# Decoder block on one core: the order of transposes, evictions and a normalisation at the head of the loop's turn

### What does this kernel compute?

```python
x = x + self_attention(layernorm(x), Wk, Wq, Wv)               # causal, one head of 256
x = x + cross_attention(layernorm(x), ctx, mask, Wq, ..., bo)  # 16 heads of 16, 77 keys
x = x + ffn(layernorm(x), router_w, router_bias, sw1, sw3, sw2, ew1, ew2)
```

### Which lines change?

Three orders change, all at the head of the loop's turn, and no instruction is added or taken away. On TensorE and ScalarE the third group of tile 0's transposes, with its high-part eviction, goes ahead of the transposes of the next pair's rows. On VectorE the normalisation of the next pair's rows goes behind the first low-part eviction, the first softmax sum of tile 1 goes behind the second, and the third low-part eviction goes ahead of the rows' evictions.

```diff
 # ScalarE
             with act.Fori(0, PAIRS - 1) as i:
                 probs_hi(i, 0, 0)
                 probs_hi(i, 0, 1)
+                probs_hi(i, 0, 2)
                 transposed_hi(2 * i + 2, 0)
                 transposed_hi(2 * i + 2, 1)
-                probs_hi(i, 0, 2)
                 mixed_hi(i + 1, 0)
...
 # VectorE
             with dve.Fori(0, PAIRS - 1) as i:
+                probs_lo(i, 0, 0)
                 norm_apply_ahead(i + 1)
-                probs_lo(i, 0, 0)
                 probs_lo(i, 0, 1)
+                sums(i, 1, 0)
+                probs_lo(i, 0, 2)
                 transposed_lo(2 * i + 2, 0)
                 transposed_lo(2 * i + 2, 1)
-                sums(i, 1, 0)
                 sums(i, 1, 1)
                 mixed_lo(i + 1, 0)
-                probs_lo(i, 0, 2)
                 mixed_lo(i + 1, 1)
...
 # TensorE
                 transpose_probs(i, 0, 0)
                 transpose_probs(i, 0, 1)
                 scores(i, 2, 1)
+                transpose_probs(i, 0, 2)
                 transpose_x1(i + 1, 0)
                 transpose_x1(i + 1, 1)
-                transpose_probs(i, 0, 2)
                 mixed(i + 1, 0)
```

### Where does the old version spend its time?

The page is one execution under the profiler, slowest core; times in us unless marked ns, Lnnn a source line. Parts: engine busy times, 40 slices in busy tenths (PEclk is TensorE's granted clock), DMA queues, the critical chain, the costliest instruction groups (busy, mean ns, idle before and its releaser), DMA issues.

```text
span 462.3 us, 8170 instructions
## 1 busy us (share of the span) xinstructions
PE 390.1 (84%) x2616; PEld 347.6 (75%) x2616; DVE 330.0 (71%) x777; ACT 177.5 (38%) x330; POOL 165.7 (36%) x152
## 2 busy tenths in 40 slices
PE   5799658969698787969647799988899999999996
PEld 4587447958587686858537788876799999998885
DVE  1657896997789787997978568656565555676665
ACT  3173223443353433533324324353344444443421
POOL 2082562135023522125423540574710004440760
PEclk9999889999999899999979669798899999999999
DMA  8820438920200101010420005124434446743451
GB/s 239 258 81 17 78 52 255 308 26 12 25 3 9 19 9 19 0 19 9 113 85 0 1 0 181 69 106 159 138 119 140 141 146 175 215 152 118 144 149 45
DMA packets 63104, 44.33 MB, mean 96 GB/s; under 512 B 30067, under 2 KB 59875, under 8 KB 63075
## 3 DMA queue, kind: packets, MB, share of 16 engines
q1 hardware_dynamic: 60003, 35.55, 27.5%
q0 software_dynamic: 3072, 8.39, 5.8%
HBM read 22.48 MB, written 20.19 MB: 92 GB/s over the span
## 4 chain that ended last, share of the span: by engine, by line
PE 51%; DVE 28%; issue 7%; POOL 5%; ACT 4%; DMA 2%; DVEq 1%; SPq 1%; POOLq 0%; ACTq 0%
PE psS L292 7%; PE psS L294 6%; PE psS L293 6%; DVE c_neg_max L1157 4%; DVE c_exp L1165 4%; PE psO L292 3%; PE psO L294 3%; PE psO L293 3%; PE psM L292 3%; DVE c_probT_lo L862 3%; PE psM L294 2%; PE psM L293 2%; POOL qT_lo L474 2%; DMA ctx_raw<-in_ctx 2%; DVE c_sum L1172 2%
## 5 line engine op out<-in xcount | busy, mean ns | idle before, releaser
L481 POOL TENSOR_TENSOR c_prob<-c_exp,c_inv 128x616 f32<-128x616 f32 x32 | 42.3, 1372 | 107.3 <-DVE c_inv L1174 97.6
L533 POOL DMA_INDIRECT y_back<-ys_dram,slot_i x32 | 31.9, 997 | 80.5 <-DMA ys_dram<-y_rows 63.7
L1560 PE MATMUL psE<-ident,c_prob 128*128 128x128 f32 x160 | 27.8, 291 | 23.1 <-DVE c_probT_lo L862 23.1
L862 DVE TENSOR_TENSOR c_probT_lo<-psE,c_probT_hi 128x512 fp32r<-128x512 f32 (+1 forms) x48 | 28.6, 595 | 20.2 <-ACT c_probT_hi L563 19.5
L1560 PEld LDWEIGHTS psE<-ident,c_prob 128*128 128x128 f32 x160 | 19.2, 147 | 27.0 <-DVE c_probT_lo L862 17.4
L522 POOL DMA_INDIRECT xs_dram<-xn,slot_i x32 | 31.6, 986 | 21.7 <-DVE slot_i L1045 12.5
L630 ACT ACTIVATE c_exp<-c_exp 128x616 f32<-128x616 f32 x32 | 22.6, 717 | 39.2 <-DVE c_exp L1165 39.2
L563 ACT ACTIVATE c_probT_hi<-psE 128x512 fp32r<-128x512 f32 (+1 forms) x48 | 25.2, 525 | 32.3 <-PE psE L1560 32.0
L862 DVE TENSOR_TENSOR hT_lo<-psS,hT_hi 128x512 fp32r<-128x512 f32 x24 | 16.6, 691 | 26.0 <-ACT hT_hi L563 26.0
L292 PE MATMUL psS<-e_w_hi,xsT_lo 128*128 x96 | 29.8, 310 | 2.9 <-DVE xsT_lo L862 2.6
L1165 DVE TENSOR_TENSOR c_exp<-psS,c_neg_max 128x308 f32<-128x308 f32 x64 | 27.7, 474 | 3.4
(11 more groups left out here) (264 smaller groups left out, 1357.1 us busy)
## 6 DMA issues: line engine op xcount, KB each, us to landing
xs_dram<-xn SPq DMA_DIRECT2D x2, 3072.0 KB, 15.6
xs_rows<-xs_dram SPq DMA_DIRECT2D x24, 256.0 KB, 3.0
ys_dram<-y_rows SPq DMA_DIRECT2D x24, 256.0 KB, 2.2
e_w_lo<-in_L_ffn_ew SPq DMA_DIRECT2D x16, 256.0 KB, 4.5
x<-in_x SPq DMA_DIRECT2D x1, 1536.0 KB, 9.0
s_raw<-in_L_ffn_sw SPq DMA_DIRECT2D x3, 512.0 KB, 9.7
out_x<-x SPq DMA_DIRECT2D x3, 512.0 KB, 3.3
vb<-v_dram SPq DMA_DIRECT2D x64, 20.0 KB, 2.2
```

Source lines behind the costliest of these rows:

```text
L481: g.tensor_tensor(c_prob[:, f, 0:KEYS, :].rearrange("p k h -> p h k"), c_exp[:, f, :, :], rep(c_inv[:, f, :], 2, [P, HT, KEYS]), ALU.mult) ...
L533: g.indirect_dma_start(out=y_back[:, t % ROWS_BACK, k, :], out_offset=None, in_=ys_dram[h], in_offset=bass.IndirectOffsetOnAxis(ap=slot_i[ ...
L862: return d.tensor_tensor(out, in0, in1, ALU.subtract)
L1560: last = t_.transpose(psE[:, (g - 4 * n) * P:(g - 4 * n + 1) * P], c_prob[:, f, c * KROWS:(c + 1) * KROWS, :].rearrange("p k h -> p (k h)" ...
```

### How long did it take before?

| | before |
|---|---|
| device time, median of 3 runs | 466.09 us (463.41 to 467.78) |
| the profiled execution: time, span | 464.0 us, 462.3 us |
| mean granted TensorE clock | 0.948 |
| TensorE busy | 390.1 us (84% of the span) |
| VectorE busy | 330.0 us (71%) |
| ScalarE busy | 177.5 us (38%) |
| GpSimd busy | 165.7 us (36%) |
| chain that ended last, by engine | PE 51%, DVE 28%, issue 7%, POOL 5%, ACT 4% |

### What was expected?

At the head of the turn a chain through VectorE, ScalarE and TensorE, waiting on one accumulator bank, was taken as the bound; 3 x 0.65 = 1.95 us less about 0.4 gave +1.5 us, 467.6 us, range 464.5 to 470.5.

### Did it help?

Run time went up by 0.8%.

| | before | after |
|---|---|---|
| device time, median of 17 runs each, in turn on the same chip | 464.44 us (460.08 to 467.80) | 467.97 us (464.12 to 474.47) |
| ratio after / before | | 1.008, 95% interval 1.0049 to 1.0112 |
| the profiled execution: time, span | 464.0 us, 462.3 us | 465.72 us, 464.0 us |
| mean granted TensorE clock | 0.948 | 0.943 |
| TensorE, VectorE, ScalarE, GpSimd busy | 390.1, 330.0, 177.5, 165.7 us | 391.0, 330.4, 177.6, 165.8 us |

The kernel became slower by 0.8%: 3.7 us (2.3 to 5.2) by the ratio, 3.5 us between the medians. The engines do the same work; the difference is waiting and, in part, TensorE's clock. The ratios here leave out executions that lie well above a kernel's fastest; since times scatter by 2 to 3% with the clock, the medians of all runs stand beside them.

A forecast was written before the change was run, and what follows sets the result against it.

The forecast's parts named there:

- The normalisation's move is free: VectorE, head of turn: 1.38 us of normalisation just fit the 1.38 us idle behind the first low-part eviction; about free.
- The rows start 0.7 us late, and the mixing product with them: TensorE: third group waits until about 123.8, rows begin near 124.1, 0.7 us late; mixing product moves by 0.6 to 0.7.
- the sum: Whole loop: 3 turns x 0.65 = 1.95 us, less about 0.4 us in the first turn, gives +1.5 us.
- The softmax sum, moved ahead, buys nothing: VectorE: tile 1's first sum was hidden under the mixing product, so its earlier place buys nothing.
- The first turn gives back 0.4 us: First turn, where no projection precedes: may give back about 0.4 us of the loss.
- The way to a faster end: Third eviction leaves the mixing evictions, first sum 2 us sooner; tile 1's transposes earlier return 0.4 to 0.7 us a turn: 464.5 us.

The follow-up runs named there:

- changed kernel's second trace: The changed kernel with no edit, timed and traced again beside the kernel before: medians 468.05 against 462.04 us, ratio 1.0105 (1.0042 to 1.0168).

### Why the prediction had the direction and the mechanism, and less than half of the size

The measured outcome: 464.44 to 467.97 us, ratio 1.008 (1.0049 to 1.0112), 3.7 us slower; 1.5 us slower (467.6 us) was forecast. That 467.6 lies so near to 467.97 us is luck: the forecast started from 466.09 us, the median of three runs, which is 1.65 us above the median of 17. The main cause is the third group of tile 0's probability transposes. Put ahead of the next pair's rows on TensorE, it must wait until VectorE has emptied the one bank of the group before it, and the rows' transposes, their evictions and the mixing product wait behind it. That costs 0.73 us in each of the loop's three turns, 2.2 us in all: 52.65 against 51.92 us for a turn at the upper clock, 54.10 against 53.37 us for one with a fall of the clock, and in the first turn 7.84 against 7.11 us from VectorE's last step ahead of the loop to the mixing product. With this one move alone a turn took 52.63 us. With the third group written to a bank of its own, so that the wait is gone, it took 52.22 us: 0.43 us of the 0.73 is the wait, and 0.30 us the group's own transposes and evictions ahead of the rows'.

- **The normalisation's move is free.** The prediction held that the first low-part eviction waits for ScalarE in any case and that the normalisation fits the idle time behind it. That was right: with this move alone a turn took 51.95 us (51.92 before), and the second eviction starts as long after the last addition as before (4.17 and 4.20 us).
- **The rows start 0.7 us late, and the mixing product with them.** Right: measured 0.70 us for both. The forecast put 0.65 us a turn into the sum; a turn grew by 0.73, so nothing behind the product took it up.
- **The softmax sum, moved ahead, buys nothing.** Right: GpSimd began on it 5.97 us after the last addition (125.75 - 119.78) and not 8.16 (127.05 - 118.89), but with the sum left in its old place and only the third group moved, a turn took 52.63 us against 52.65 with the whole change.
- **The first turn gives back 0.4 us. This step failed.** The forecast took it off the sum because in the first turn no projection stands ahead of the transposes; by that, the first low-part eviction would start sooner without the normalisation in front. But it waits for ScalarE here too. ScalarE evicts in program order behind an exp, and it is that exp that ends late. The timeline of ScalarE with the change, first turn:

```profile
66.31 0.72 ACT L630 ACTIVATE c_exp<-c_exp 128x616 f32<-128x616 f32 x1 [0.96 <-DVE c_exp L1165]
66.93 0.58 ACT L563 ACTIVATE c_probT_hi<-psE 128x512 fp32r<-128x512 f32 x1
```

  VectorE's last shift ahead of the loop (it subtracts the maximum, L1165) and its first low-part eviction, before and then after the change:

```profile
66.92 0.86 DVE L1165 TENSOR_TENSOR c_exp<-psS,c_neg_max 128x308 f32<-128x308 f32 x2
69.05 0.69 DVE L862 TENSOR_TENSOR c_probT_lo<-psE,c_probT_hi 128x512 fp32r<-128x512 f32 x1
```

```profile
65.41 0.86 DVE L1165 TENSOR_TENSOR c_exp<-psS,c_neg_max 128x308 f32<-128x308 f32 x2
67.55 0.69 DVE L862 TENSOR_TENSOR c_probT_lo<-psE,c_probT_hi 128x512 fp32r<-128x512 f32 x1 [1.27 <-ACT c_probT_hi L563]
```

  The high-part eviction starts right behind the exp and ends at 67.51; the low part starts at 67.55, 2.14 us after the shift. Before the change it was 2.13 us (69.05 - 66.92). Nothing came back, and the first turn paid the full 0.73 us: the mixing product starts 7.84 us after the shift (73.25 - 65.41), 7.11 before (74.03 - 66.92). In the changed kernel's second trace the clock was at its lower level in this stretch; there the low part came 3.03 us after the shift (68.08 - 65.05), and it was TensorE's transposes that ScalarE waited for, 0.78 us.
- **The sum had no term for TensorE's clock.** The order's 2.2 us lie just under the interval, 2.3 to 5.2 us; what is above them goes at least in part with the clock, which was lower in the runs of the changed kernel. In a second timing of the same two kernels on one chip the mean granted clock was 0.9305 against 0.9395. A straight line through 88 timed runs of six variants, with an offset for each, gives 2.8 us for each 0.01 of clock: an estimate of 2.5 us there, beside 5.2 us between the two means (468.0 and 462.8). By the same line, at one and the same clock, the changed kernel is 3.0 us above the one before, the third group's move alone 3.0 us, the change with a bank of its own 0.5 us, and the normalisation's move alone 0.8 us below (estimates, with standard errors of 0.6 to 0.9 us): the order in which the turns put them. Inside a turn a fall of the clock cost 1.4 to 1.7 us in these traces (54.10 against 52.65, 53.65 against 52.22, 53.61 against 51.95). In the changed kernel's first trace one such stretch lay under the first turn's mixing product, at 0.54; in its second trace it lay elsewhere. With TensorE's wait before the mixing product filled by idle transposes the median was 468.48 us, no better. Whether the change itself makes the clock fall more often was not settled.
- **The clock's two levels.** Where the clock was low under the first turn's mixing product, 0.43 us passed from the start of one 512-column matmul to the next (74.02 to 74.45); at the upper level, in turn 2, it was 0.227 us (2.27 us for ten, 127.92 to 130.19). The page TensorE: Matmul & The Clock Gate of the Trainium skill (Part 1: The HAM clock gate) gives 426.7 ns at 1.2 GHz and 215.7 ns at 2.4 GHz. The trace agrees at the lower level and is about 5% above the page at the upper.
- **The way to a faster end** (with the third eviction out of the way of the mixing evictions, and an earlier sum for GpSimd, tile 1's transposes might start earlier) was not seen: these transposes stand behind the `values` products in TensorE's order, which moved with the mixing product, and they started 13.84 us after the last addition (133.62 - 119.78), 13.15 before (132.04 - 118.89).

### What carries over to other kernels?

In this kernel a group that waits for a shared PSUM bank was better placed behind independent work that filled the wait; the same instructions in the other order put the wait on the chain, and no engine's busy time showed it (TensorE 390.1 and 391.0 us). Read the price of a reorder from whole turns of a loop at the same granted clock: 52.65 against 51.92 us told more here than the medians of 17 runs. Before a step counts on an eviction that "could start sooner", look at what stands ahead of it on the engine that ends the wait.

### What did the hardware show that was not expected?

Executions of one and the same kernel spread from 458.35 to 468.82 us (29 runs of the kernel before), with mean granted clocks from 0.926 to 0.945. In the traces the clock falls to its lower level in stretches whose places differ from one execution to the next: the changed kernel had one at 73 to 77 us in one trace and none there in another. A fall in a turn cost 1.45 us when the turn's mean was 0.97; a seemingly larger drop, a mean of 0.94, cost little more, 1.48 us (54.17 against 52.69) and, with only the normalisation moved, 1.66 us (53.61 against 51.95). Part of the spread does not go with the clock: ahead of the loop, where all the kernels run the same code, VectorE's last step ended at 67.78 us in the trace before and at 66.27 us in the changed kernel's, both at a mean clock of 0.95 up to there.
